# Expert blocks: the second matmul in three float32r passes

### What does this kernel compute?

```python
h = gelu(einsum('nd,edf->enf', x_flat, w1) + b1)       # D = 256, FF = 1024
out = einsum('enf,efd->end', h, w2) + b2
# layer 0 only: res = x_flat + out, normalised per expert, then * gamma + beta
y = einsum('end,ne->nd', expert_out, gates)
```

### Which lines change?

The second matmul becomes three float32r matmuls for each of the sixteen. ScalarE copies the next block's `w2` to its high part after that of `w1` (2048 elements per partition), and copies each pair of Gelu chunks (512 elements) to its high part. VectorE subtracts to get the low part of each pair, before its other work on that block. Pool subtracts to get the low part of `w2`, in layer 0 after the gathers and before the reciprocal root, in layer 1 between the gather and the scatter. Also `high_w2(0, 0)` and `low_w2(0, 0)` run once ahead of the first block.

```diff
+            def high_w2(pair, u):
+                act.wait_ge(w2_loaded[u], pair * 16 + 16)
+                act.activation(w2h[:, u, :, :], w2s[:, u, :, :], ACT.Copy).then_inc(w2h_ready, 1)
+
             high_w1(0, 0)
+            high_w2(0, 0)
 
             def body(pair, u, last):
                 act.wait_ge(b1_loaded[u], pair * 16 + 16)
                 for f in range(FC):
                     act.wait_ge(h_ready, at(pair, u, FC, f + 1))
                     act.activation(hT[:, f, :], h_bank(f), ACT.Gelu, bias=b1s[:, u, f:f + 1]).then_inc(hT_ready, 1)
+                    if f % 2:
+                        act.wait_ge(hT_ready, at(pair, u, FC, f + 1))
+                        act.activation(hTh[:, f - 1:f + 1, :], hT[:, f - 1:f + 1, :], ACT.Copy).then_inc(hTh_ready, 1)
                 if not last:
                     high_w1(pair + u, 1 - u)
+                    high_w2(pair + u, 1 - u)
...
-                pe.wait_ge(w2_loaded[u], pair * 16 + 16)
+                pe.wait_ge(w2l_ready, at(pair, u, 1, 1))
                 for f in range(FC):
                     if f == FC // 2 and not last:
                         turn(pair + u, 1 - u)
-                    pe.wait_ge(hT_ready, at(pair, u, FC, f + 1))
+                    if f % 2 == 0:
+                        pe.wait_ge(hTl_ready, at(pair, u, FC // 2, f // 2 + 1))
                     for t in range(BC):
-                        i = pe.matmul(bank[:, 4 + 2 * u + t, 0:D], hT[:, f, t * P:t * P + P], w2s[:, u, f, :],
-                                      start=(f == 0), stop=(f == FC - 1))
+                        for n, (h, w) in enumerate(((hTl, w2h), (hTh, w2l), (hTh, w2h))):
+                            i = pe.matmul(bank[:, 4 + 2 * u + t, 0:D], h[:, f, t * P:t * P + P], w[:, u, f, :],
+                                          start=(f == 0 and n == 0), stop=(f == FC - 1 and n == 2))
...
+            def low_w2(pair, u):
+                pool.wait_ge(w2h_ready, at(pair, u, 1, 1))
+                pool.tensor_tensor(w2l[:, u, :, :], w2s[:, u, :, :], w2h[:, u, :, :].bitcast(F32), ALU.subtract).then_inc(w2l_ready, 1)
+
             gather(0)
             gather(1)
+            low_w2(0, 0)
...
                 if n + 2 < NB:
                     pool.wait_ge(xb_ready, BC * (n + 1))
                     gather(n + 2)
+                if not last:
+                    low_w2(pair + u, 1 - u)
                 pool.wait_ge(mv_ready, at(pair, u, BC, BC))
...
-                elif n + 2 < NB:
-                    gather(n + 2)
+                else:
+                    if n + 2 < NB:
+                        gather(n + 2)
+                    if n + 1 < NB:
+                        low_w2((n + 1) // 2, (n + 1) % 2)
                 scatter(n)
...
             def body(pair, u, last):
+                for f in range(0, FC, 2):
+                    dve.wait_ge(hTh_ready, at(pair, u, FC // 2, f // 2 + 1))
+                    dve.tensor_tensor(hTl[:, f:f + 2, :], hT[:, f:f + 2, :], hTh[:, f:f + 2, :].bitcast(F32),
+                                      ALU.subtract).then_inc(hTl_ready, 1)
                 if not last:
                     low_w1(pair + u, 1 - u)
                     take_xT(pair + u, 1 - u)
```

More of the change, by code:

```diff
@@ L1494, in experts @@
         w2s = sb("w2s", [P, 2, FC, D])
+        w2h = sb("w2h", [P, 2, FC, D], F32R)
+        w2l = sb("w2l", [P, 2, FC, D], F32R)
         b1s = sb("b1s", [P, 2, FC])
@@ L1500, in experts @@
         hT = sb("hT", [P, FC, BLOCK])
+        hTh = sb("hTh", [P, FC, BLOCK], F32R)
+        hTl = sb("hTl", [P, FC, BLOCK], F32R)
         xb = sb("xb", [P, BC, D])
@@ L1518, in experts @@
         h_ready, hT_ready = sem("h_ready"), sem("hT_ready")
+        w2h_ready, w2l_ready, hTh_ready, hTl_ready = sem("w2h_ready"), sem("w2l_ready"), sem("hTh_ready"), sem("hTl_ready")
         out_ready, out_taken = sem("out_ready"), sem("out_taken")
```

### Where does the old version spend its time?

One profiled execution on the slowest core, in us unless ns is written; L12 is line 12 of the kernel. 1 busy time (PEld: TensorE's weight loads), 2 busy tenths in 40 slices (PEclk: granted clock), 3 DMA queues, 4 the chain that ended last, 5 costly groups with the idle time before them and its releaser, 6 DMA issues. The chain is left out here.

```text
span 3157.7 us, 47150 instructions
## 1 busy us (share of the span) xinstructions
PE 2735.4 (87%) x17808; PEld 1874.9 (59%) x17808; DVE 1683.2 (53%) x3002; ACT 1407.5 (45%) x2587; POOL 1290.7 (41%) x832
## 2 busy tenths in 40 slices
PE   7999999798599973888885899998998999778994
PEld 5665666465589971455453555664665565447993
DVE  3544444433445544666665567667657657532334
ACT  5867675421034431665553344444444444213441
POOL 3656564301145541111111466656655656302321
PEclk9999999899599996999987899999999999878997
DMA  2000000100277754534321000000000000105663
GB/s 81 1 1 1 1 1 1 58 21 22 62 211 236 234 180 107 102 59 77 76 34 54 12 11 21 11 11 21 11 8 18 7 11 4 34 1 194 215 215 122
DMA packets 156719, 200.95 MB, mean 64 GB/s; under 512 B 29264, under 2 KB 123728, under 8 KB 156496
## 3 DMA queue, kind: packets, MB, share of 16 engines
q1 hardware_dynamic: 146496, 175.61, 20.1%
q0 software_dynamic: 8064, 22.03, 2.3%
q10 hardware_dynamic: 1936, 0.30, 0.1%
HBM read 166.96 MB, written 27.79 MB: 62 GB/s over the span
## 5 line engine op out<-in xcount | busy, mean ns | idle before, releaser
L2574 POOL TENSOR_TENSOR c_es<-c_es,c_E 128x1024 f32<-128x1024 f32 x186 | 443.8, 2386 | 173.9 <-ACT c_E L2679 159.7
L2776 DVE TENSOR_REDUCE c_half_max<-bank 128x2 f32<-128x1024 f32 x256 | 312.9, 1222 | 199.5 <-PE bank L2981 194.0
L1636 PE MATMUL bank<-e_w2s,e_hT 128*128 128x256 f32 x1344 | 303.5, 379 | 0.0
L2679 ACT ACTIVATE c_E<-bank 128x1024 f32<-128x1024 f32 x256 | 249.2, 1025 | 102.2 <-PE bank L3007 102.0
L1599 ACT ACTIVATE e_hT<-bank,e_b1s 128x256 f32<-128x256 f32 x336 | 159.5, 476 | 297.3 <-PE bank L1625 296.9
L1636 PEld LDWEIGHTS bank<-e_w2s,e_hT 128*128 128x128 f32 x1344 | 249.0, 190 | 30.5
L3020 PE MATMUL bank<-c_E,c_V 128*64 128x512 f32 x1024 | 254.4, 618 | 0.0
L1703 DVE TENSOR_TENSOR e_w1l<-e_w1s,e_w1h 128x2048 fp32r<-128x2048 f32 x42 | 96.3, 2292 | 270.5 <-ACT e_w1h L1591 270.5
L1974 POOL TENSOR_TENSOR t_A<-t_keys_r,t_wT 128x512 f32<-128x512 f32 x64 | 65.5, 1054 | 393.3 <-ACT t_wT L2050 393.3
L3007 PE MATMUL bank<-c_q_split,c_k_split 64*128 64x512 f32 x1536 | 219.8, 390 | 0.0
L250 POOL TENSOR_TENSOR a_es<-a_es,a_E 128x1024 f32<-128x1024 f32 x64 | 151.7, 2371 | 141.0 <-ACT a_E L330 136.1
(11 more groups left out here) (364 smaller groups left out, 5844.9 us busy)
## 6 DMA issues: line engine op xcount, KB each, us to landing
e_w1s<-in_dram SPq DMA_DIRECT2D x42, 1024.0 KB
e_w2s<-in_dram SPq DMA_DIRECT2D x42, 1024.0 KB, 6.2
e_row<-in_dram SPq DMA_DIRECT2D x88, 128.0 KB, 5.6
e_fetched<-y_rows SPq DMA_DIRECT2D x16, 512.0 KB, 7.3
t_QS<-t_parts SPq DMA_DIRECT2D x64, 128.0 KB, 4.6
t_KS<-t_parts SPq DMA_DIRECT2D x64, 128.0 KB, 6.5
c_w_raw<-in_dram SPq DMA_DIRECT2D x64, 128.0 KB, 2.3
c_ctx<-in_dram SPq DMA_DIRECT2D x4, 1024.0 KB, 12.2
```

Source lines behind the costliest of these rows:

```text
L1636: i = pe.matmul(bank[:, 4 + 2 * u + t, 0:D], hT[:, f, t * P:t * P + P], w2s[:, u, f, :], start=(f == 0), stop=(f == FC - 1))
L2574: pool.tensor_tensor(into, into, chunk, ALU.add).then_inc(es_ready, 1)
L2679: act.activation(E[:, m % ER, :, :], src, ACT.Exp).then_inc(e_ready, 1)
L2776: dve.tensor_reduce(half_max[:, u % 4, :], bank[:, 4:6, :], AX.X, ALU.max, negate=True).then_inc(half_ready, 1)
```

### How fast was the old version?

| what | value |
|---|---|
| time, median of 3 | 3159.59 us (3154.97 to 3160.52) |
| profiled execution | 3159.57 us, span 3157.7 us |
| PE / DVE / ACT / POOL busy over the span | 87% / 53% / 45% / 41% |
| stretch 870 to 1168 us (blocks of layer 0) | PE 293.11 us busy of 298.00, DVE 153.59, ACT 123.88, POOL 162.86; PE clock 0.99 |
| stretch 2870 to 3115 us (blocks of layer 1) | PE 240.80 us busy of 245.00, DVE 78.97, ACT 101.31, POOL 68.78; PE clock 1.00 |
| one block of either layer | 13.00 us, start to start |
| Pool in one layer-0 block | both `e_xb` adds 1.42 us, `e_ve` 0.26 us, `e_rstd` 0.81 us |

### What happened to the run time?

Slower: a run takes 1.2% more time than it did.

The changed kernel takes 3191.78 us, median of 4 (3187.93 to 3194.52), beside 3157.28 for the kernel before (3149.57 to 3160.52): ratio 1.012, 95% interval 1.010 to 1.0141. It is about 34 us slower. The span of the profiled execution is 3187.4 us (3157.7 before).

A forecast was written before the change was run, and what follows sets the result against it. The prediction took Pool to bound layer 0, at likeliest 13.8 us per block, and the w1 chain to bound layer 1. Sum: 3159.6 - 5 (layer 1) + 18 (layer 0) + 2 (filling first blocks) = 3175 us, range 3148 to 3205.

The forecast's parts named there:

- The gain on TensorE, 1.3 us per block: Second matmul, both layers: three float32r passes give back about 1.3 us per block, 53 us over 42 blocks, if TensorE stays the bound.
- Layer 1 is bound by the split of w1, at about 12.7 us: Layer 1: a copy of 0.6 to 0.8 us precedes the w1 chain; 0.2 to 0.4 us per block kept, about -5 us.
- Layer 0 is bound by Pool: Layer 0: Pool, with the w2 subtraction of 4.8 us added, becomes the bound; the 23 blocks add about 18 us.
- The length of Pool's loop, 13.8 us: Layer 0: 12.5 us of Pool work plus idle make 14.2 us; a shorter second gather gives 13.1; likeliest 13.8 per block.
- The root sits behind the subtraction, so TensorE really waits: Layer 0: Pool's root follows its w2 subtraction, VectorE's hidden-row low parts follow the root, so TensorE waits; no separate size.

### Why was the prediction wrong?

The prediction had the direction, and 3175 us with a range of 3148 to 3205, which holds the time of 3191.8 us; but it forecast a loss of 15 us, and 34 us were measured. The main cause is the period of a layer-0 block, 15.4 us where 13.8 were forecast: Pool's new subtraction of `w2` makes Pool's loop the bound, as said, but the rest of the loop did not keep the durations it had before. Step by step:

**The gain on TensorE, 1.3 us per block: nearly right.** Three float32r matmuls start 0.12 us apart and replace one float32 matmul of about 0.43 us. In layer 1 the second matmul, with the transposes in its middle, took 7.16 us before (2960.73 to 2967.89) and takes 6.0 (2995.50 to about 3001.5): 1.2 us less. Little of it reaches the total. Even with Pool's subtraction of `w2` mostly left out in layer 0 the kernel took 3147.9 us, 6 us less than the kernel before by the ratio 0.9981 (interval 0.9966 to 0.9995), where 1.3 us in all 42 blocks would be 53 us; that kernel runs at the limit of the next step.

**Layer 1 is bound by the split of w1, at about 12.7 us: right.** The prediction said that a copy put before the chain last Gelu, high `w1`, low `w1`, transposed rows uses up its 1.04 us of slack, and leaves 0.2 to 0.4 us per block, 5 us in all. Measured: 12.67 us per block instead of 13.00, and 5.5 us over 18 intervals; TensorE waits about 0.8 us in each of these blocks. With the copies of the hidden rows cut from 0.63 to 0.26 us the period fell by just that, to 12.30 us.

**Layer 0 is bound by Pool: right in mechanism, and the main cause of the outcome.** The period of a layer-0 block went from 13.00 to 15.38 us, +43 us over 22 intervals, because Pool's work in a block forms a loop of 15.4 us, 4.66 us of it the new subtraction. With seven eighths of that subtraction left out, the period fell to 12.67 us, and the time from 3191.8 to 3147.9 us. That shows it; the 44 us are more than the whole loss.

**The length of Pool's loop, 13.8 us: this is the step that failed.** It was mis-sized by 1.6 us. Layer 0 was to lose 18 us and lost 43; the first blocks, which ran faster than 15.4 us, kept it from being more, and the rest of the program, 8 us shorter in the profiled runs, hid part of it in the total; that part differs from run to run and is luck. The sum had been 14.2 us, from the durations of the kernel before. The measured loop against it:

| term | summed | measured |
|---|---|---|
| subtraction of `w2` | 4.8 | 4.66 |
| two gathers | 3.15 | 2.77 + 0.96 = 3.73 |
| two scatters | 2.06 | 1.09 + 1.48 = 2.57 |
| adds, variance, root | 2.49 | 1.42 + 0.29 + 0.81 = 2.52 |
| idle in the loop | 1.7 | 1.9 |
| sum | 14.2 | 15.4 |

So the sum was 1.2 us short: 0.6 in the gathers, 0.5 in the scatters, 0.2 in the gaps, against 0.1 too much for the subtraction. The price of the subtraction itself was right. Then the sum was lowered by a further 0.4 to 13.8 because the gather, slow beside VectorE's long subtraction, might move away from it. It went the other way. Pool's loop fixes when VectorE may start its work: Pool's root releases VectorE's final rows, the low parts of the hidden rows follow, then the low part of `w1`, and these run just when Pool issues its scatters and gathers. The gather became 2.77 us. With VectorE's subtraction of `w1` cut to an eighth the gather took 1.01 us, the period fell by 1.76 us to 13.62, and the kernel took 3153.8 us, the same as the kernel before within its interval. So 1.76 of the 2.4 us that a block lost go away with this meeting of the two engines. It costs that much only since Pool's subtraction has made Pool's loop the bound: before, the second gather was slow too, 2.2 us, but Pool then stood idle for 3.45 us in each block until the variance came. Pool before (start us, us, idle before it and what ended that):

```profile
1005.10 1.42 POOL L1672 TENSOR_TENSOR e_xb<-e_xs,e_row 128x256 f32<-128x256 f32 x2
1006.79 1.00 POOL L1651 DMA_INDIRECT e_xs<-x_rows,m_source  x1 [0.27 <-POOL e_xb L1672]
1008.10 2.20 POOL L1651 DMA_INDIRECT e_xs<-x_rows,m_source  x1 [0.30 <-issue]
1013.75 0.26 POOL L1678 TENSOR_SCALAR e_ve<-e_mv 128x2 f32<-128x2 f32 x1 [3.45 <-DVE e_mv L1732]
```

The second scatter took 1.48 us instead of 0.97, beside VectorE's low parts of the hidden rows; no run changed that alone, so its cause is not shown.

**"The root sits behind the subtraction, so TensorE really waits": half right.** TensorE did wait, 2.2 us per block for the hidden rows' low parts. But with the root moved ahead of the subtraction the kernel took 3223.9 us, slower still: VectorE's scaling of the two tiles of rows by the root, 0.88 us otherwise, then took 5.19 us beside the subtraction, and TensorE's wait grew to 3.2 us per block. So this order does not take the wait away; whether the root's place behind the subtraction costs anything by itself is not shown.

How the two engines hold each other up can be read from the rows. VectorE instructions with two SBUF operands and Pool's additions and subtractions took turns instead of running side by side: the pair of VectorE operations that took 0.85 us took 4.61 beside Pool's subtraction of 4.66 us, and VectorE's subtraction of `w1` ended 2.16 us after Pool's two adds, about the 2.29 us that it took in the kernel before. The Trainium skill says in "SBUF — State Buffer", section "SBUF: two separate sides", of what VectorE and Pool share: "The shared pair is an **exclusive lock**, not a bandwidth split". These rows agree. The page gives the pair to whichever instruction starts first; the recorded starts do not show that here, as the row of VectorE's subtraction starts 0.35 us before the adds, which were not delayed.

Pool's gather waited for VectorE in the same way: issued during the subtraction of `w1`, it ended 0.89 us after it and took 2.77 us, and it took 1.01 us with that subtraction cut to an eighth. Here the same page of the Trainium skill says something else: it names VectorE's two-port performance modes as what stalls a DMA issued by Pool, and says in section "Who interferes with whom" that a `tensor_tensor` did not. The measurement decides: this two-input `tensor_tensor` did hold up the gather.

TensorE's clock is not the cause. In two blocks of layer 0 that follow each other in the changed kernel (stretch, PE, PEld, DVE, ACT and POOL busy, granted clock, DMA share, GB/s), the mean granted clock was 1.00 and 0.89 of full speed (part of the second block ran at the lower level, 1.2 GHz), and the block's period was 15.4 us in both (15.40 and 15.38 between the starts of VectorE's `w1` subtraction):

```profile
1003.50:1018.90 15.40, 12.13 (x100) 11.79 (x100) 14.64 (x18) 9.78 (x15) 13.49 (x10) 1.00 0.61 197
1018.90:1034.30 15.40, 13.21 (x100) 13.05 (x100) 13.96 (x18) 8.84 (x15) 13.48 (x10) 0.89 0.61 196
```

### What carries over to other kernels?

Before work is moved to an engine that is "only 41% busy" over the span (Pool here), add up that engine's loop in the stage in question, with the waits that the order forces. Pool stood idle for 3.45 us of a 13.00 us block and got 4.66 us of new work: with every other duration as before that is already 14.2 us. Where Pool and VectorE both get long two-operand work, do not take the durations of the trace before for the sum, since they meet at new places: count the overlap of each Pool instruction, the issue of a gather too, with VectorE's two-operand instructions as a wait, and take the upper end. And when a saving is on the busiest engine, look for the next chain behind it: here the chain that feeds TensorE had 1.04 us of slack and got a copy of 0.63 us, and of a saving of 1.2 us in a layer-1 block 0.33 was left.

### What did the runs show of the hardware?

- A Pool subtraction of 128x2048 float32 elements took 4.55 to 4.66 us in the steady blocks of layer 0, 2.3 ns per element and partition, twice the 2.29 us that VectorE needs for the same shape. In layer 1 it mostly took 4.89: there its row starts 0.43 us before the end of VectorE's subtraction of `w1`. In two blocks that overlap was 0.23 and 0.13 us, and it took 4.70 and 4.60: without the overlap, 4.46 to 4.47 us each time.
- VectorE's recorded durations contain the time it is held up: a subtraction of 256 elements per partition was recorded as 2.07 us beside Pool's adds, where one of 512 elements took 0.69 us in layer 1. A long mean in a group is therefore no measure of the work; `e_w1l` of the same shape was 2.29 us in layer 1 and 3.93 in layer 0.
- The mean granted clock in layer 0 fell from 0.99 before to 0.94 in the changed kernel, whose TensorE waits 2.2 us in each block for the hidden rows, and was 1.00 in the kernel whose `w1` subtraction was cut, although TensorE there still waited 1.8 us in each block (36.3 us in 20 waits) for them. No run separates what made it fall.
